# Earlier load of the first expert weights, scaling folded behind two absolute maxima, and a new order

**Profile.** One profiled execution on the slowest core, in us unless ns is written; L12 is line 12 of the kernel. 1 busy time (PEld: TensorE's weight loads), 2 busy tenths in 40 slices (PEclk: granted clock), 3 DMA queues, 4 the chain that ended last, 5 costly groups with the idle time before them and its releaser, 6 DMA issues.

```text
span 381.6 us, 10534 instructions
## 1 busy us (share of the span) xinstructions
PE 359.5 (94%) x4033; PEld 267.7 (70%) x4042; DVE 246.7 (65%) x740; ACT 246.6 (65%) x513; POOL 139.1 (36%) x138
## 2 busy tenths in 40 slices
PE   8899999999999999999977599899999999999996
PEld 7554456845557684687554479787888888898795
DVE  1754444458688787888899386859765865454244
ACT  1457665553367775777874788789987895565630
POOL 0550000004276788654666586625321120021000
PEclk9999999999999999999999699999999999999999
DMA  8953579779997566289605000000000000000000
GB/s 267 367 168 122 184 169 178 183 191 255 240 287 185 139 161 138 76 195 199 142 0 202 20 1 3 0 2 1 2 30 0 2 1 2 27 3 2 28 0 29
DMA packets 58229, 40.06 MB, mean 105 GB/s; under 512 B 36693, under 2 KB 55517, under 8 KB 57924
## 3 DMA queue, kind: packets, MB, share of 16 engines
q1 hardware_dynamic: 51480, 34.79, 34.9%
q10 hardware_dynamic: 6699, 4.60, 4.1%
HBM read 21.65 MB, written 17.73 MB: 103 GB/s over the span
## 4 chain that ended last, share of the span: by engine, by line
PE 82%; DVE 6%; ACT 5%; DMA 3%; issue 2%; DVEq 0%; SPq 0%; ACTq 0%
PE ps L1250 14%; PE ps L1052 9%; PE ps L1090 8%; PE ps L1128 8%; PE ps L1036 4%; PE ps L1030 4%; PE ps L1233 4%; PE ps L1112 4%; PE ps L1235 3%; PE ps L1234 3%; PE ps L1006 3%; PE ps L995 3%; PE ps L1092 2%; DMA RP<-in_ew 2%; PE ps L1154 2%
## 5 line engine op out<-in xcount | busy, mean ns | idle before, releaser
L450 POOL TENSOR_TENSOR RS<-RS,mx 128x1232 f32<-128x1232 f32 x16 | 35.9, 2249 | 80.2 <-DVE mx L819 80.2
L1250 PEld LDWEIGHTS ps<-RE,RP 128*128 128x128 f32 x512 | 60.6, 192 | 3.3 <-issue 1.6
L1250 PE MATMUL ps<-RE,RP 128*128 128x128 f32 x512 | 61.8, 275 | 0.1
L701 ACT ACTIVATE RP<-ps,RL 128x512 f32<-128x512 f32 x64 | 43.7, 685 | 20.6 <-PE ps L1235 20.1
L940 DVE SCALAR_TENSOR_TENSOR x<-ps,RL,x 128x128 f32<-128x128 f32 x128 | 36.0, 343 | 29.7 <-PE ps L1250 28.1
L1090 PE MATMUL ps<-keysA,qT 128*128 128x512 f32 (+1 forms) x96 | 43.2, 531 | 1.4 <-DVE RS L813 1.4
L454 POOL TENSOR_TENSOR RS<-RS,fac 128x1232 f32<-128x1232 f32 x16 | 36.0, 2249 | 18.0 <-DVE fac L829 17.4
L1128 PE MATMUL ps<-outV,RT 128*128 128x128 f32 (+1 forms) x320 | 38.8, 276 | 0.9 <-DVE x L873 0.9
L1128 PEld LDWEIGHTS ps<-outV,RT 128*128 128x128 f32 (+1 forms) x320 | 37.2, 192 | 3.0 <-issue 1.8
L1052 PEld LDWEIGHTS ps<-RP 64*32 64x32 f32 x2048 | 24.5, 106 | 19.4 <-issue 17.5
L1052 PE MATMUL ps<-RP 64*32 64x108 f32 x2048 | 37.2, 259 | 0.4 <-issue 0.2
(11 more groups left out here) (152 smaller groups left out, 687.9 us busy)
## 6 DMA issues: line engine op xcount, KB each, us to landing
skew_scratch<-RP SPq DMA_DIRECT2D x64, 216.0 KB, 3.8
RS<-skew_scratch SPq DMA_DIRECT2D x64, 154.0 KB, 4.3
vo_scratch<-RW ACTq DMA_DIRECT2D x1, 2464.0 KB
outV<-vo_scratch SPq DMA_DIRECT2D x4, 576.0 KB, 4.9
x<-in_x SPq DMA_DIRECT2D x4, 256.0 KB, 9.5
RE<-in_ew SPq DMA_DIRECT2D x1, 1024.0 KB, 4.8
RP<-in_ew SPq DMA_DIRECT2D x1, 1024.0 KB, 6.9
out<-x SPq DMA_DIRECT2D x4, 256.0 KB, 2.1
```

Of the source, the lines that this page charges most:

```text
L450: nc.gpsimd.tensor_tensor(s_heads(t), s_heads(t), wide(mx, t), ALU.subtract).then_inc(sm_sub, 1)
L701: nc.scalar.activation(ehT[:, k, :], ps[:, e1_bank(g, k), :], ACT.Silu, bias=eb1[:, k:k + 1]).then_inc(eh_done, 1)
L1250: last = nc.tensor.matmul(ps[:, e2_bank(g, e), D * k:D * k + D], ehT[:, 2 * e + i, P * k:P * k + P], ew2[:, 2 * e + i, :], start=(i == 0), ...
```

**Timings so far.**

- median of 3 runs: 383.34 us (382.96 to 384.02)
- the profiled execution: its own time / span: 383.52 us / 381.6 us
- TensorE busy: 359.5 us, 94% of the span
- VectorE / ScalarE busy: 246.7 us / 246.6 us, 65% each
- GpSimd busy: 139.1 us, 36%
- chain that ended last: PE / DVE / ACT / DMA: 82% / 6% / 5% / 3%

**Task.**

```python
def _act_quant(x):
    scale = 127.0 / jnp.clip(jnp.max(jnp.abs(x), axis=-1, keepdims=True), 1e-05)
    xq = jnp.clip(jnp.round(x * scale), -128.0, 127.0) / scale
...
gate = jax.nn.silu(_bitlinear(x, w_gate))
up = _bitlinear(x, w_up)
return _bitlinear(gate * up, w_down)
...
logits = jax.nn.silu(t @ rw1 + rb1) @ rw2 + rb2
vals, idx = jax.lax.top_k(logits, K)
...
eh = jax.nn.silu(jnp.einsum('td,edh->teh', t, ew1) + eb1[None])
eo = jnp.einsum('teh,ehd->ted', eh, ew2) + eb2[None]
y = t + jnp.einsum('te,ted->td', w, eo)
...
x = x + _L0_xattn_ref(_layernorm(x, axis=-1), ctx_1024, ctx_1024, ...)
x = x + _L0_ffn_ref(_layernorm(x, axis=-1), ...)
x = x + _L1_xattn_ref(_layernorm(x, axis=-1), ctx_1024, ctx_1024)
x = x + _L1_ffn_ref(_layernorm(x, axis=-1), ...)
```

**Change tried.** ew1 is issued ahead of the nine small loads, behind a wait for the last bd alone; ew2 keeps its wait. Each has a semaphore of its own: ScalarE's sp step waits for ew1, the first n step for ew2, and GpSimd's sp step waits for the last c. Behind an absolute maximum (step fi, once a group, and fg, once a tile) the factor 1/127 joins the clamp, so the separate multiplication by 127 goes, and inv and hinv come out of the reciprocal. ORDER is new from end to end: the same steps in another sequence.

```diff
 ORDER = """
-qs1 hb0 hk0 qs2 ha0 hb1 bd0 ha1 bd1 qs3 hk1 bd2 bd3 hk2
...
-c14 mx14 gx0 c15 fq1 mx15 nm11 ex14 nm12 gn0 sp0 ex15 gh0 pv10 pt11 go0 rs0 nm13
...
+hk0 hb0 ha0 hk1 bd0 qs1 ha1 hk2 bd1 bd2 hk3 bd3 hb1 ha2
...
+c14 ex12 ex13 mx14 c15 mx15 nm11 fq1 nm12 ex14 gn0 sp0 pv10 ex15 gh0 pt11 go0 rs0 pu11 nm13
...
 """
@@ SyncE
+                sp.wait_ge(bd_done, UNITS)
+                load(ew1, "ew1", in_ew1)
                 load(ctxT2, "ctxT", in_late)
...
                 sp.wait_ge(c_done, 3 * T)
-                load(ew2, "ew2", in_experts)
-
-                sp.wait_ge(bd_done, UNITS)
-                load(ew1, "ew1", in_experts)
+                load(ew2, "ew2", in_ew2)
@@ GpSimd, sp_step
                     pool.wait_ge(sp_hi, i + 1)
+                    pool.wait_ge(c_done, 3 * T)
@@ ScalarE, sp_step
-                    act.wait_ge(in_experts, 16 * 2)
+                    act.wait_ge(in_ew1, 16)
@@ VectorE, fi_step
-                    link(nc.vector.tensor_scalar(am[:, s], am[:, s], 1e-5, None, ALU.max))
-                    link(nc.vector.reciprocal(inv[:, s], am[:, s]))
-                    nc.vector.tensor_scalar(inv[:, s], inv[:, s], 127.0, None, ALU.mult).then_inc(xi_done, 1)
+                    link(nc.vector.tensor_scalar(am[:, s], am[:, s], 1e-5, 1.0 / 127.0, ALU.max, ALU.mult))
+                    nc.vector.reciprocal(inv[:, s], am[:, s]).then_inc(xi_done, 1)
...
@@ VectorE, fg_step
-                    link(nc.vector.tensor_scalar(hm[:, one], hm[:, one], 1e-5, None, ALU.max))
-                    link(nc.vector.reciprocal(hinv[:, one], hm[:, one]))
-                    nc.vector.tensor_scalar(hinv[:, one], hinv[:, one], 127.0, None, ALU.mult).then_inc(hs_done, 1)
+                    link(nc.vector.tensor_scalar(hm[:, one], hm[:, one], 1e-5, 1.0 / 127.0, ALU.max, ALU.mult))
+                    nc.vector.reciprocal(hinv[:, one], hm[:, one]).then_inc(hs_done, 1)
...
@@ TensorE, n_step
+                    if (g, e) == (0, 0):
+                        pe.wait_ge(in_ew2, 16)
```

More of the change, by code:

```diff
@@ L68 @@
 ORDER = """
-qs1 hb0 hk0 qs2 ha0 hb1 bd0 ha1 bd1 qs3 hk1 bd2 bd3 hk2 bd4 hk3 bd5 wt0 ms0 ha2 ka0 hb2 bd6 bd7 ka1 bd8 hb3 ha3 bd9 qn1 bd10 bd11 ka2 bd12 ha4 bd13 ka3 hb4 bd14 ka4 bd15 ka5 bd16 bd17 ka6 bd18 ka7 bd19 ha5 hb5 rd0 qn2 ha6 qn3 bd20 hv0 bd21 hv1 rd1 bd22 hv2 bd23 hv3 hb6 vo0 ws0 hb7 ha7 vo1 rd2 bd24 vo2 bd25 rd3 vo3 bd26 vo4 bd27 vo5 bd28 vo6 bd29 vo7 bd30 bd31 qw0 rd4 ha8 vw0 hb8 ha9 bd32 hb9 bd33 c0 mx0 rd5 bd34 bd35 rd6 c1 vi0 vi1 mx1 ha10 ex0 c2 bd36 c3 bd37 ex1 nm0 bd38 hb10 bd39 c4 bd40 mx2 ha11 pt0 bd41 mx3 nm1 rd7 bd42 hb11 pu0 bd43 c5 bd44 ex2 c6 nm2 hb12 mx4 rd8 pt1 ex3 bd45 mx5 ha12 pu1 bd46 pv0 nm3 ex4 bd47 pt2 mx6 bd48 ha13 pv1 pu2 bd49 ex5 hb13 rd9 nm4 ex6 c7 bd50 rd10 pt3 mx7 bd51 pu3 nm5 pv2 ex7 pt4 nm6 bd52 pv3 ya0 nm7 pu4 bd53 pt5 rd11 bd54 yx0 bd55 c8 xb0 mx8 ha14 hb14 c9 bd56 ha15 bd57 ex8 yn0 hb15 mx9 fs0 ex9 c10 bd58 nm8 pv4 fn0 bd59 fi0 bd60 pu5 bd61 fx0 c11 rd12 bd62 bd63 mx10 pt6 fq0 pu6 nm9 rd13 pv5 mx11 fg0 pt7 pv6 pu7 fg1 pt8 xb1 pv7 vi2 ya1 fh0 fh1 ft0 fg2 ft1 pu8 fg3 yx1 ex10 rd14 fh2 pv8 rd15 c12 yn1 fd0 fh3 fs1 fd1 ft2 pt9 nm10 ft3 fd2 fn1 c13 mx12 pu9 mx13 fd3 pt10 pu10 ex11 fi1 fx1 ex12 ex13 gs0 pv9 c14 mx14 gx0 c15 fq1 mx15 nm11 ex14 nm12 gn0 sp0 ex15 gh0 pv10 pt11 go0 rs0 nm13 xb2 pu11 fg4 pt12 rx0 pu12 pv11 vi3 fg5 rn0 pt13 nm14 pv12 fh4 ya2 m0.0 rh0 m0.1 fh5 pu13 rl0 ft4 m0.2 pt14 nm15 pv13 pu14 fg6 yx2 m0.3 pv14 ft5 pt15 rw0 fd4 yn2 fs2 fg7 m0.4 rb0 n0.0 fh6 sp1 pu15 fn2 fi2 m0.5 ft6 fx2 pv15 m0.6 n0.1 fd5 fh7 ya3 fq2 m0.7 fd6 fg8 ft7 m0.8 fd7 yx3 fh8 gs1 n0.2 m0.9 ft8 fg9 m0.10 gx1 xb3 n0.3 fg10 fd8 m0.11 gn1 fh9 yn3 fs3 m0.12 gh1 n0.4 fh10 m0.13 go1 rs1 fn3 n0.5 ft9 m0.14 ft10 rx1 fi3 n0.6 fg11 m0.15 fd9 rn1 fx3 n0.7 rh1 m1.0 fh11 m1.1 rl1 fq3 m1.2 fd10 m1.3 ft11 m1.4 m1.5 rw1 fd11 m1.6 gs2 m1.7 rb1 fg12 gx2 fh12 m1.8 n1.0 m1.9 n1.1 gn2 fg13 m1.10 gh2 fh13 n1.2 m1.11 go2 rs2 ft12 n1.3 fg14 m1.12 m1.13 ft13 n1.4 rx2 m1.14 fd12 fg15 rn2 fh14 fh15 n1.5 fd13 rh2 m1.15 m2.0 ft14 rl2 m2.1 n1.6 m2.2 m2.3 fd14 ft15 m2.4 m2.5 rw2 fd15 m2.6 gs3 n1.7 m2.7 m2.8 rb2 gx3 m2.9 n2.0 gn3 n2.1 m2.10 gh3 n2.2 m2.11 go3 m2.12 rs3 n2.3 m2.13 n2.4 n2.5 rx3 m2.14 rn3 m2.15 n2.6 rh3 m3.0 m3.1 rl3 m3.2 n2.7 m3.3 m3.4 m3.5 m3.6 rw3 m3.7 m3.8 rb3 m3.9 m3.10 n3.0 m3.11 m3.12 n3.1 m3.13 m3.14 n3.2 m3.15 n3.3 n3.4 n3.5 n3.6 n3.7
@@ new lines @@
+hk0 hb0 ha0 hk1 bd0 qs1 ha1 hk2 bd1 bd2 hk3 bd3 hb1 ha2 wt0 hb2 qn1 bd4 bd5 ka0 bd6 bd7 ha3 ka1 bd8 bd9 ka2 bd10 qs2 hb3 bd11 ka3 bd12 ha4 bd13 qs3 hb4 bd14 ka4 bd15 ka5 bd16 bd17 ka6 hb5 ka7 rd0 bd18 ha5 bd19 rd1 hb6 ha6 qn2 qn3 ws0 bd20 hv0 bd21 hv1 bd22 rd2 hv2 hv3 bd23 vo0 ha7 vo1 bd24 vo2 bd25 rd3 vo3 bd26 bd27 ms0 vo4 hb7 vo5 bd28 vo6 bd29 vo7 bd30 qw0 rd4 ha8 bd31 hb8 ha9 hb9 bd32 vw0 c0 rd5 mx0 bd33 bd34 c1 bd35 mx1 rd6 ex0 bd36 c2 bd37 ha10 nm0 hb10 ex1 c3 vi0 vi1 mx2 bd38 pt0 bd39 c4 bd40 nm1 rd7 pu0 bd41 ex2 hb11 bd42 ha11 mx3 c5 nm2 bd43 bd44 pt1 mx4 ha12 bd45 bd46 ex3 c6 hb12 mx5 pu1 bd47 nm3 ha13 ex4 rd8 mx6 bd48 pv0 rd9 pt2 nm4 bd49 ex5 pv1 ex6 c7 bd50 pu2 mx7 nm5 bd51 rd10 hb13 pt3 bd52 pu3 ha14 rd11 bd53 xb0 nm6 ex7 pv2 bd54 pt4 nm7 pv3 ya0 pu4 c8 hb14 mx8 yx0 c9 yn0 bd55 hb15 mx9 bd56 ex8 pt5 fs0 bd57 ex9 ha15 nm8 pv4 fn0 c10 fi0 bd58 bd59 fx0 c11 bd60 mx10 bd61 nm9 pu5 mx11 bd62 bd63 pt6 fq0 pv5 ex10 nm10 pu6 fg0 pt7 pv6 pu7 fg1 fh0 pt8 pv7 vi2 ya1 fh1 ft0 fg2 rd12 xb1 pu8 rd13 ft1 fg3 rd14 pv8 yx1 fh2 ex11 fh3 yn1 c12 fd0 fs1 ft2 fd1 pt9 mx12 ft3 fd2 fn1 c13 fd3 fi1 pu9 gs0 mx13 rd15 pt10 fx1 pv9 pu10 gx0 c14 ex12 ex13 mx14 c15 mx15 nm11 fq1 nm12 ex14 gn0 sp0 pv10 ex15 gh0 pt11 go0 rs0 pu11 nm13 fg4 pt12 rx0 pu12 pv11 vi3 rn0 nm14 xb2 nm15 fh4 fg5 pt13 pv12 sp1 ya2 pu13 m0.0 rh0 pt14 m0.1 rl0 fh5 ft4 pv13 pu14 fg6 m0.2 pv14 yx2 yn2 ft5 m0.3 pt15 rw0 fd4 fs2 fg7 m0.4 fh6 pu15 fn2 rb0 n0.0 m0.5 fi2 ft6 fx2 pv15 n0.1 m0.6 fd5 xb3 ya3 fh7 fq2 m0.7 fd6 fg8 ft7 m0.8 yx3 fd7 m0.9 gs1 fh8 n0.2 fg9 m0.10 ft8 n0.3 gx1 fg10 m0.11 gn1 fh9 m0.12 yn3 fs3 fh10 gh1 fd8 n0.4 m0.13 go1 rs1 ft9 n0.5 fn3 m0.14 fd9 n0.6 fi3 rx1 ft10 fg11 m0.15 rn1 n0.7 fx3 rh1 m1.0 fh11 m1.1 rl1 fq3 m1.2 fd10 m1.3 ft11 m1.4 m1.5 rw1 fd11 m1.6 m1.7 gs2 rb1 fg12 m1.8 m1.9 n1.0 gx2 m1.10 fg13 gn2 n1.1 gh2 fh12 n1.2 fh13 m1.11 go2 m1.12 rs2 ft12 n1.3 fg14 rx2 n1.4 fh14 m1.13 ft13 fg15 fd12 n1.5 rn2 m1.14 m1.15 rh2 fd13 fh15 m2.0 ft14 m2.1 rl2 n1.6 m2.2 fd14 m2.3 m2.4 ft15 m2.5 m2.6 rw2 fd15 gs3 m2.7 n1.7 rb2 n2.0 n2.1 gx3 gn3 m2.8 m2.9 gh3 n2.2 m2.10 go3 rs3 n2.3 m2.11 m2.12 n2.4 n2.5 rx3 m2.13 rn3 m2.14 m2.15 rh3 n2.6 m3.0 m3.1 rl3 m3.2 n2.7 m3.3 m3.4 m3.5 m3.6 rw3 m3.7 m3.8 rb3 m3.9 m3.10 n3.0 m3.11 n3.1 m3.12 m3.13 n3.2 m3.14 m3.15 n3.3 n3.4 n3.5 n3.6 n3.7
@@ L218, in build @@
         in_x = [sem(f"in_x{g}") for g in range(GROUPS)]
-        in_r, in_a, in_wq, in_ctx, in_wv, in_wk, in_wo, in_ffn, in_small, in_first, in_const, in_mask, in_late, in_experts = (
-            sem(f"in_{n}") for n in ("r", "a", "wq", "ctx", "wv", "wk", "wo", "ffn", "small", "first", "const", "mask", "late", "experts"))
+        in_r, in_a, in_wq, in_ctx, in_wv, in_wk, in_wo, in_ffn, in_small, in_first, in_const, in_mask, in_late, in_ew1, in_ew2 = (
+            sem(f"in_{n}") for n in ("r", "a", "wq", "ctx", "wv", "wk", "wo", "ffn", "small", "first", "const", "mask", "late", "ew1", "ew2"))
         pe_job, act_job, dve_job = sem("pe_job"), sem("act_job"), sem("dve_job")
@@ L851, in fi_step @@
                     link(nc.vector.tensor_reduce(out=am[:, s], in_=xf, axis=AX.X, op=ALU.max, apply_absolute_value=True))
-                    link(nc.vector.tensor_scalar(am[:, s], am[:, s], 1e-5, None, ALU.max))
-                    link(nc.vector.reciprocal(inv[:, s], am[:, s]))
-                    nc.vector.tensor_scalar(inv[:, s], inv[:, s], 127.0, None, ALU.mult).then_inc(xi_done, 1)
+                    link(nc.vector.tensor_scalar(am[:, s], am[:, s], 1e-5, 1.0 / 127.0, ALU.max, ALU.mult))
+                    nc.vector.reciprocal(inv[:, s], am[:, s]).then_inc(xi_done, 1)
                     for k in range(2):
-                        last = nc.vector.tensor_scalar(dq[:, k, s], am[:, s], wmean[:, k:k + 1], 1.0 / 127.0, ALU.mult, ALU.mult)
+                        last = nc.vector.tensor_scalar(dq[:, k, s], am[:, s], wmean[:, k:k + 1], None, ALU.mult)
                     last.then_inc(dq_done, 1)
@@ L865, in fg_step @@
                     link(nc.vector.tensor_reduce(out=hm[:, one], in_=h, axis=AX.X, op=ALU.max, apply_absolute_value=True))
-                    link(nc.vector.tensor_scalar(hm[:, one], hm[:, one], 1e-5, None, ALU.max))
-                    link(nc.vector.reciprocal(hinv[:, one], hm[:, one]))
-                    nc.vector.tensor_scalar(hinv[:, one], hinv[:, one], 127.0, None, ALU.mult).then_inc(hs_done, 1)
-                    nc.vector.tensor_scalar(hdq[:, one], hm[:, one], wmean[:, 2:3], 1.0 / 127.0, ALU.mult, ALU.mult)
+                    link(nc.vector.tensor_scalar(hm[:, one], hm[:, one], 1e-5, 1.0 / 127.0, ALU.max, ALU.mult))
```

(2 more changed lines are left out.)

**Outcome.** Faster: a run takes 0.71% less time than it did.

| | before | after |
|---|---|---|
| median, 19 runs each | 383.2 us (382.33 to 384.23) | 380.69 us (378.86 to 382.68) |
| ratio after / before | | 0.9929, interval 0.9909 to 0.995 |
| the profiled execution: time / span | 383.52 / 381.6 us | 382.64 / 380.8 us |
| TensorE busy | 359.5 us | 361.0 us |
| VectorE busy | 246.7 us | 244.6 us |

The change is faster by 2.5 us, where 6.5 us had been forecast. The executions of the changed kernel lie further apart than those of before, and their mean granted clock goes with it. The seven with a clock of 1.00 took 378.86 to 379.37 us, the five with 0.989 took 382.23 to 382.68 us. The profiled one is one of these five.

The account below looks back on a forecast made before the run. The prediction took TensorE to bound nearly the whole kernel. It summed 4.0 (early load) + 1.5 (clock) + 1.0 (removed multiplication) = 6.5 us, giving 376.8 us, range 373.5 to 381.5 us.

Parts of the forecast that it names:

- TensorE bounds the kernel, and gains lie where it stands still: Nearly whole kernel: TensorE bounds it; idle 4.4 of 43.6 us before the last score product, 6.0 of the next 11.6.
- The early load takes 4.0 us out of the wait behind the weights: After the last score product: ScalarE waits 4.60 us for ew1; issuing its load earlier saves 4.0 us.
- Without the stall the clock no longer falls there, 1.5 us: Behind the weights' gap: the clock, at 0.89 then 0.64, should not fall; 1.8 us possible, 1.5 us counted.
- The removed multiplication, 1.0 us: Multiplication by 127: 0.15 us per tile, mostly hidden later; one group 1 instance took 1.91 us; 1.0 us for both.
- Nothing for the new order elsewhere, where TensorE is already full: Rest of the kernel, where TensorE is already full: the new ORDER was counted as no gain.
- The strongest way to a slower kernel: Attention tail before the last score product: new order adds 8 us TensorE idle, ending near 385 us; slower given 0.06.

**Why the gain was less than half of the forecast.**

The main cause: the new order placed VectorE's last copy of a band unit (0.37 us of work) behind three reductions of the softmax, and TensorE, which needs that copy before the feed-forward layer's first transposes, stood still for 2.94 us. Moving this one copy ahead of two of them, on VectorE alone, brought the changed kernel from 380.69 to 376.62 us, and the wait was gone. With the early load and the folded factor in the old order the kernel took 378.66 us; moving the copy behind two of the reductions there brought a wait of 2.58 us at the same place and 381.31 us, 2.65 us more. In 12 of the 19 executions of the changed kernel the mean granted clock was below 1.00; in one that was profiled it stood at 0.50, its lower level, for 5.6 us behind the wait, which is 2.8 us of lost work. Of the Trainium skill, the page "TensorE: Matmul & The Clock Gate", section "Part 1: The HAM clock gate", says that "the default state is throttled, and activity releases the throttle", and that the number of slow matmuls at a kernel's start changes from run to run of the same kernel. The traces agree, here in the middle of a kernel: 20 matmuls behind the same 2.94 us wait took 4.47 us in one execution and 2.40 us in another.

Point by point:

- **TensorE bounds the kernel, and gains lie where it stands still.** Right, and it is also what undid the gain: a new 2.94 us of standing still passed to the end nearly whole (at a clock of 1.00 the span was 377.5 us with it and 374.4 us without).
- **The early load takes 4.0 us out of the wait behind the weights.** Right in mechanism and size at that place. The load by itself moved the third layer's product with the context 4.11 us forward, and the stretch from the last score product to it fell from 11.4 to 7.6 us, with the load alone as with the whole change. The last exponential met GpSimd's subtraction, as counted: in the whole change ScalarE waited 0.59 us for it.
- **Without the stall the clock no longer falls there, 1.5 us.** Right in part. In both profiles of the changed kernel and in that with the load alone it did not fall there, and with the load alone the next product of probabilities and values came 5.34 us forward, 1.2 us more than the product with the context. But only 4.7 us of it were left at the end of that span, and the load alone measured 4.5 us in all, where 5.5 had been counted. Nor did the clock stay up in every execution: with the early load in the old order, with or without the folded factor, the mean was 0.995 in seven of eight. In the profiled one of these, with the folded factor, it stood at 0.50 from 206 to 208 us, and the stretch from the last score product to the product with the context took 8.5 us instead of 7.6.
- **The removed multiplication, 1.0 us.** Not shown: 0.56 us by the difference of two medians whose ranges overlap. Whether the delay of 1.91 us would vanish or pass to a neighbour had been left open; in the old order it passed to the neighbour. With the load alone the multiplication by 127 again took 1.91 us, and ScalarE waited 2.0 us for it. With the factor folded, ScalarE's wait was gone, but the two multiplications behind it on VectorE (dq) took 2.16 us in place of 0.35 us:

```profile
193.48 2.16 DVE L855 TENSOR_SCALAR dq<-am,wmean 128x4 f32<-128x4 f32 x2
```

With the new order none of these multiplications took over 0.23 us. In the trace of before the slow one stood beside GpSimd's subtraction of maxima, from 192.50 to 196.96 us, and ended at 196.98 us; in the old order with the factor folded the subtraction ended at 195.48 us and the two multiplications at 195.64 us. The Trainium skill says in "SBUF — State Buffer", section "SBUF: two separate sides", that VectorE and GpSimd share one pair of ports, and that between a GpSimd operation and an operation of VectorE that needs this pair, the one that starts first has it for the whole instruction. The ends in both traces agree, but no run here isolates it.

- **Nothing for the new order elsewhere, where TensorE is already full.** This is the step that failed. The order moved the time both ways. From the first feed-forward transposes to the last score product it took 37.7 us in the old order (with the early load and the folded factor) and 34.8 us in the changed kernel with the copy moved; from the start of the product with the context to the end that kernel took 167.5 us against 165.4 us. Net, by the medians, the repaired order is 2.0 us faster than the old one. Of the 1.6 us between the two profiled spans, about 0.9 us lies in the stretch in between, where the clock fell in the old order's execution alone (8.5 against 7.6 us), so how much of the gain is the order's own at an equal clock stays open. The order as laid out cost about 2.0 us instead, because of the one copy.
- **The strongest way to a slower kernel: the new order starves the attention tail ahead of the last score product, 8 us of idle time.** The place and the kind were right, the size was not. The new wait lies there, on VectorE's sequence. With the fallen clock it took about 5.7 us, of which the rest of that stretch, in its new order, gave back about 3.

The early load, its effect on the clock and the folded factor were worth 5.1 us together in the old order (383.74 to 378.66 us), not 6.5. The rest of the miss is the new order as laid out: the wait at the first transposes and the clock behind it, less what that order gave.

**What to carry to other kernels.**

When one list orders all engines, read the new list once for each engine: find every short operation that releases another engine, and ask what long ones now stand ahead of it in its own queue. A sequence that is full in the engine that bounds the work can still be broken by 0.4 us of work on another. When the runs of a kernel spread more than before, compare the granted clocks of the executions: one added wait may cost its own length in each, and about as much again in those in which the clock falls behind it.

**What was not expected of the hardware.**

A wait of TensorE of 2.94 us stood ahead of a fallen clock in one profiled execution (0.50 for 5.6 us) and not in another, with the same instructions and the same wait. The clock also fell without any wait of that length: with the early load and the folded factor in the old order, these windows of the profiled execution show a granted clock of 0.95 and 0.76 (the third column from the right),

```profile
200.00:206.00 6.00, 4.02 (x17) 2.04 (x16) 5.66 (x8) 4.22 (x8) 4.16 (x2) 0.95 0.48 154
206.00:212.00 6.00, 6.00 (x41) 5.59 (x40) 3.45 (x7) 4.57 (x7) 5.78 (x4) 0.76 0.06 23
```

two groups of matmuls take 1.50 and 3.64 us, where they take 1.05 and 2.39 us with the load alone,

```profile
204.98 1.50 PE L1177 MATMUL ps<-RL 128*77 128x512 f32 x2 [0.96 <-ACT RL L656]
206.28 3.64 PE L1126 MATMUL ps<-outV,RT 128*128 128x128 f32 x20
```

and the waits of TensorE from 200 us on, up to 212 us, are these in the same kernel:

```profile
...
PE ps L1177 <- ACT RL L656: 1.0, 1, 1.0
PE ps L1165 <- ACT qT L630: 0.8, 1, 0.8
PE ps L1088 <- DVE RS L813: 0.2, 1, 0.2
```

Several short waits in a row thus stood ahead of a slower clock as well. That they caused it was not tried.
